# Output projection of attention: even token tiles in array rows 0 to 31, odd ones in rows 32 to 63

## The diff under test

Two neighbouring tiles are transposed back together, as 64 columns into 64 rows, so that the even tile lies in rows 0 to 31 and the odd one in rows 32 to 63. Wo is loaded twice, once into each set of rows. In the first three chunks the projection of all four tiles is issued at key tile 10, where before it was two at 10 and two at 12; even tiles go to one bank and odd ones to another. ScalarE scales the two banks one after the other behind one semaphore. In the last chunk each half is still done at its old place, with its two tiles in two banks. The waits on the load semaphore go from 64 to 80 for the extra load.

```diff
         biasneg = ar("biasneg", [P, 2 * NG])
-        wo_sb = ar("wo_sb", [NH * HD, D])
+        wo_sb = ar("wo_sb", [2 * NH * HD, D])
         bob = ar("bob", [P, D])
...
         x2T = ar("x2T", [P, KD, CW])
-        onT = ar("onT", [NH * HD, CW])
+        onT = ar("onT", [2 * NH * HD, CW // 2])
         arena.close()
...
+        def rows_at(b):
+
+            return slice(NH * HD * b, NH * HD * b + NH * HD)
+
         def act_bank(n):
...
-        O_THIS, O_LAST, BACK_AT, WO_AT = (2, 4), (0, 4), (0, 7), ((0, 10), (0, 12))
+        O_THIS, O_LAST, BACK_AT, WO_AT = (2, 4), (0, 4), (0, 7), (0, 10)
         XN_AT, Q_AT = ((0, 9), (0, 11)), ((1, 3), (1, 6))
...
             sp.dma_start(bob[:, :], bo.partition_broadcast(P)).then_inc(s_gate, 16)
-            sp.dma_start(wo_sb[:, :], Wo).then_inc(s_rwts, 16)
+            for b in range(2):
+                sp.dma_start(wo_sb[rows_at(b), :], Wo).then_inc(s_rwts, 16)
             sp.dma_start(rw_sb[:, :, :], rw.rearrange("(k p) e -> p k e", p=P)).then_inc(s_rwts, 16)
...
-            def scale_wo(c, half, bank):
-
-                act.wait_ge(s_W, 2 * c + half + 1)
+            def scale_wo(c, odd, bank):
+
+                act.wait_ge(s_W, c + 1)
                 act.wait_ge(s_x2st, 16 * (c + 1))
                 at_least(act, s_X, KD * c)
-                nc.scalar.activation(x2[:, 2 * half:2 * half + 2, :], ps[:, bank, :].rearrange("p (t d) -> p t d", d=D), ACT.Copy,
+                nc.scalar.activation(x2[:, odd:CT:2, :], ps[:, bank, :].rearrange("p (t d) -> p t d", d=D), ACT.Copy,
                                      scale=tg[:, 0:1]).then_inc(s_wt, 1)
...
                 ts = part_tiles(c, half)
-                a, b = P * ts[0], P * ts[-1] + P
-                take(onT[:, a:b], ps[0:NH * HD, bank, a:b], s_Nt)
+                a, b = P * (ts[0] // 2), P * (ts[-1] // 2) + P
+                take(onT[:, a:b], ps[0:2 * NH * HD, bank, a:b], s_Nt)
...
                         take_N(c - 1, 0, next_bank())
-                    if c > 0 and (r, kt) in WO_AT:
-                        scale_wo(c - 1, WO_AT.index((r, kt)), next_bank())
+                    if c > 0 and (r, kt) == WO_AT:
+                        for odd in range(2):
+                            scale_wo(c - 1, odd, next_bank())
                     if c + 1 < NC and (r, kt) in XN_AT:
...
-                dve.wait_ge(s_W, 2 * LAST + half + 1)
+                dve.wait_ge(s_W, LAST + half + 1)
                 dve.wait_ge(s_xb, LAST + 1)
                 t = CT * LAST + UQ * half
-                nc.vector.scalar_tensor_tensor(xs[:, t:t + UQ, :], ps[:, bank, :].rearrange("p (t d) -> p t d", d=D), tg[:, 0:1], xs[:, t:t + UQ, :],
+                nc.vector.scalar_tensor_tensor(xs[:, t:t + UQ, :], ps[:, bank:bank + 2, 0:D], tg[:, 0:1], xs[:, t:t + UQ, :],
                                                ALU.mult, ALU.add).then_inc(s_x1, 1)
...
                 pe.wait_ge(s_on, o_part(c, 1, half) + 1)
-                for t in part_tiles(c, half):
-                    last = nc.tensor.transpose(ps[0:NH * HD, bank, P * t:P * t + P],
-                                               on[:, t, :, :, :].rearrange("p g h d -> p (g h d)"), ident)
+                for t in part_tiles(c, half)[::2]:
+                    a = P * (t // 2)
+                    last = nc.tensor.transpose(ps[0:2 * NH * HD, bank, a:a + P],
+                                               on[:, t:t + 2, :, :, :].rearrange("p t g h d -> p (t g h d)"), ident)
                 last.then_inc(s_N, 1)
-            def wo(c, half, bank):
-
-                pe.wait_ge(s_Nt, part_of(c, half) + 1)
-                for t in range(UQ * half, UQ * half + UQ):
-                    last = mm(ps[:, bank, D * (t % 2):D * (t % 2) + D], onT[:, P * t:P * t + P], wo_sb[:, :], start=True, stop=True)
+            def wo(c, tiles, banks):
+
+                for i, t in enumerate(tiles):
+                    a = D * (i // 2)
+                    last = mm(ps[:, banks[t % 2], a:a + D], onT[rows_at(t % 2), P * (t // 2):P * (t // 2) + P], wo_sb[rows_at(t % 2), :],
+                              start=True, stop=True)
                 last.then_inc(s_W, 1)
...
                         transpose_back(c - 1, 0, next_act((s_Nt, c)))
-                    if c > 0 and (r, kt) in WO_AT:
-                        half = WO_AT.index((r, kt))
-                        wo(c - 1, half, next_act((s_wt, 2 * (c - 1) + half + 1)))
+                    if c > 0 and (r, kt) == WO_AT:
+                        pe.wait_ge(s_Nt, c)
+                        even = next_act((s_wt, 2 * (c - 1) + 1))
+                        wo(c - 1, range(CT), (even, next_act((s_wt, 2 * c))))
                     if c + 1 < NC and (r, kt) in XN_AT:
...
                     if (u, kt) == HALF_WO:
-                        wo(LAST, 0, next_dve((s_x1, LAST + 1)))
+                        pe.wait_ge(s_Nt, LAST + 1)
+                        both = next_dve((s_x1, LAST + 1))
+                        wo(LAST, range(0, UQ), (both, both + 1))
                     if (u, kt) == HALF_B1:
...
             transpose_back(LAST, 1, 4)
-            wo(LAST, 1, 5)
+            pe.wait_ge(s_Nt, LAST + 2)
+            wo(LAST, range(UQ, CT), (5, 6))
             transpose_x2_half(1, 0)
...
```

More of the change, by code:

```diff
@@ L460, in add_rb @@
             def add_rb(c):
-                pool.wait_ge(s_rwts, 64)
+                pool.wait_ge(s_rwts, 80)
                 pool.wait_ge(s_lgr, 2 * (c + 1))
@@ L1048, in _ @@
                     nc.vector.tensor_scalar(bob[:, :], bob[:, :], tg[:, 0:1], None, ALU.mult).then_inc(s_bob, 1)
-            dve.wait_ge(s_rwts, 64)
+            dve.wait_ge(s_rwts, 80)
             for u in range(UNITS):
@@ L1443, in _ @@
             pe.wait_ge(s_bf, 1)
-            pe.wait_ge(s_rwts, 64)
+            pe.wait_ge(s_rwts, 80)
             place_max(0)
```

## What the kernel has to compute

```python
# x [1, 2048, 256], ctx [1, 1601, 256]; 8 heads of 4; 8 experts, 512 tokens each
q, k, v = split_heads(layernorm(x) @ Wq + bq), split_heads(ctx @ Wk + bk), split_heads(ctx @ Wv + bv)
attn = softmax(einsum('bhqd,bhkd->bhqk', q, k) / sqrt(32))
o = merge_heads(einsum('bhqk,bhkd->bhqd', attn, v))        # [1, 2048, 32]
x = x + tanh(g_xattn) * (o @ Wo + bo)                      # Wo [32, 256]
xf = layernorm(x).reshape(2048, 256)
G, idx = top_k(softmax(xf @ router_w + router_b).T, 512)   # each expert picks 512 tokens
eo = relu(xf[idx] @ w1 + b1) @ w2 + b2                     # w1 [8, 256, 1024], w2 [8, 1024, 256]
x = x + tanh(g_ffn) * zeros.at[idx].add(eo * G)
```

## Where the time went without the edit

| | |
|---|---|
| median time | 618.95 us |
| profiled execution, its own time | 620.54 us |
| span of the profile | 618.7 us |
| busy over the span: TensorE, VectorE, ScalarE | 542.8, 436.3, 397.9 us |
| mean granted TensorE clock | 0.932 of full speed |
| 140 to 150 us: TensorE, VectorE, ScalarE busy; clock | 9.79, 7.02, 8.54 us; 1.00 |
| 275 to 310 us: TensorE, VectorE, ScalarE busy; clock | 33.52, 32.08, 30.69 us; 1.00 |
| 352 to 360 us: TensorE, VectorE, ScalarE busy; clock | 2.87, 2.75, 2.48 us; 0.63 |

### One profiled run, no edit

The page is one execution under the profiler, slowest core; times in us unless marked ns, Lnnn a source line. Parts: engine busy times, 40 slices in busy tenths (PEclk is TensorE's granted clock), DMA queues, the critical chain, the costliest instruction groups (busy, mean ns, idle before and its releaser), DMA issues.

```text
span 618.7 us, 12507 instructions
## 1 busy us (share of the span) xinstructions
PE 542.8 (88%) x4895; PEld 327.1 (53%) x4895; DVE 436.3 (71%) x797; ACT 397.9 (64%) x771; POOL 194.3 (31%) x192
## 2 busy tenths in 40 slices
PE   5787899999999899999999833389999999999991
PEld 4432333334343343443334423269889898898981
DVE  4987969997889968899893256735766867666630
ACT  2565788997988879889888700044655646556641
POOL 4047134001600336000292020230724526437224
PEclk9976999999999999999999955569999999999997
DMA  7600000000000000000000050011735546346123
GB/s 272 225 2 1 1 1 2 3 1 37 2 35 2 2 35 1 37 1 2 35 35 2 35 169 1 17 52 42 192 98 111 152 121 139 102 103 163 17 26 34
DMA packets 23758, 35.75 MB, mean 58 GB/s; under 512 B 3443, under 2 KB 16148, under 8 KB 23572
## 3 DMA queue, kind: packets, MB, share of 16 engines
q1 hardware_dynamic: 17556, 26.56, 13.0%
q0 software_dynamic: 6144, 8.39, 7.8%
HBM read 26.56 MB, written 8.39 MB: 56 GB/s over the span
## 4 chain that ended last, share of the span: by engine, by line
PE 69%; DVE 13%; ACT 5%; issue 4%; POOL 2%; DMA 0%; POOLq 0%; DVEq 0%; ACTq 0%
PE ps L1556 15%; PE ps L1563 15%; PE ps L1370 13%; DVE mquart L968 8%; PE ps L1357 7%; PE ps L1336 6%; ACT probs L703 2%; PE ps L1272 2%; PE ps L1394 2%; PE ps L1515 2%; PE ps L1412 1%; PE ps L1529 1%; PE ps L1538 1%; ACT osb L612 1%; ACT xf L625 1%
## 5 line engine op out<-in xcount | busy, mean ns | idle before, releaser
L968 DVE TENSOR_REDUCE mquart<-ps 128x2 f32<-128x802 f32 x256 | 242.2, 989 | 38.9 <-PE ps L1336 35.5
L703 ACT ACTIVATE probs<-ps 128x512 f32<-128x512 f32 (+1 forms) x416 | 222.5, 599 | 24.6 <-PE ps L1357 21.9
L1370 PE MATMUL ps<-probs,vp 128*32 128x256 f32 (+1 forms) x1664 | 133.9, 394 | 4.2 <-ACT osb L612 4.2
L1336 PE MATMUL ps<-kpad,qrows 64*128 64x401 bf16 x512 | 91.3, 344 | 7.3 <-DVE mquart L968 4.5
L1212 DVE TENSOR_TENSOR h1l<-hf,h1h 128x512 fp32r<-128x512 f32 x64 | 44.2, 690 | 73.2 <-ACT hf L815 73.1
L1357 PE MATMUL ps<-qfull,kpad 64*128 64x256 bf16 (+1 forms) x832 | 88.7, 275 | 2.1 <-ACT xf L625 0.6
L814 ACT ACTIVATE h1h<-ps,b1T 128x512 fp32r<-128x512 f32 x64 | 43.9, 686 | 63.7 <-PE ps L1556 63.6
L1563 PE MATMUL ps<-w2h,h1h 128*128 128x256 f32 x256 | 73.8, 288 | 1.4 <-DVE h1l L1212 0.7
L1563 PE MATMUL ps<-w2l,h1h 128*128 128x256 f32 x256 | 72.4, 283 | 0.0
L1563 PE MATMUL ps<-w2h,h1l 128*128 128x256 f32 x256 | 72.3, 282 | 0.0
L582 POOL DMA_INDIRECT out<-eo,idx_put x32 | 54.8, 1714 | 29.3 <-ACT eo L824 20.1
(11 more groups left out here) (173 smaller groups left out, 663.8 us busy)
## 6 DMA issues: line engine op xcount, KB each, us to landing
w1raw<-in_L_ffn_w SPq DMA_DIRECT2D x16, 512.0 KB, 4.3
w2raw<-in_L_ffn_w SPq DMA_DIRECT2D x16, 512.0 KB, 5.2
xs<-in_x SPq DMA_DIRECT2D x4, 512.0 KB, 7.6
ctx_sb<-in_ctx SPq DMA_DIRECT2D x3, 512.0 KB, 5.7
out<-xs SPq DMA_DIRECT2D x3, 512.0 KB, 2.7
x_rows<-x SPq DMA_DIRECT2D x3, 512.0 KB, 2.7
b2b<-in_L_ffn_b SPq DMA_DIRECT2D x1, 1024.0 KB, 12.0
out<-xs SPq DMA_DIRECT2D x2, 256.0 KB, 2.0
```

Of the source, the lines that this page charges most:

```text
L703: nc.scalar.activation(out_p, ps[0:w, next_bank(), :], ACT.Exp, scale=float(SCALE)).then_inc(s_ex, 1)
L968: nc.vector.tensor_reduce(mquart[:, u % 2, t, a, :, kq], ps[:, b:b + 2, 0:MAXW], AX.X, ALU.max).then_inc(s_mr, 1)
L1336: last = mm(ps[:, bank + b, 0:MAXW], qrows[band(b), g, q:q + P], kpad[band(b), g, a, lo:lo + MAXW], start=True, stop=True)
L1370: last = mm(ps[32 * hh:32 * hh + 32, PV, 0:UW], vp[0:w, kt, g, hh, :], probs[0:w, step % PROBS, hh, :], start=(kt == 0), stop=(kt == NKT - 1))
```

## A guess before measuring

TensorE was taken as the limit; three chunks (2.9 to 4.0), the last chunk's first half (0.4 to 0.6) and tail (0.6 to 1.1) gave 3.9 to 5.8 us, after charges about 3.7: 615.2 us, 8 in 10 within 612.6 to 619.2.

## Timing with the edit

The edit hardly moved the run time (-0.36%).

The kernel after takes 616.89 us (median of 22 runs, 614.65 to 617.87) against 619.0 before (22 runs, 616.15 to 620.93): a ratio of 0.9964, interval 0.9951 to 0.9977, or 1.4 to 3.0 us less. The forecast was 615.2 us in 612.6 to 619.2; it moved the forecast way, by 2.1 us instead of 3.8. At 0.36% it is "within 0.5%", which had been given 0.40, and not "faster by over 0.5%", which had been given 0.53. The fastest executions (616.15 and 614.65 us) differ by 1.50 us, the slowest (620.93 and 617.87) by 3.06.

The account below looks back on a forecast made before the run.

Parts of the forecast that it names:

- That float32 matmuls in different row sets overlap, weight loads included: Projection: even and odd tiles in different array rows overlap; without weight-load overlap four tiles need 1.44 us, fully paired 1.07.
- the forecast 0.7 to 1.07: Projection of four tiles, per chunk: 0.7 to 1.07 us less than the 2.14 us on the chain.
- That TensorE's saved time would shorten the three chunks: First three chunks: TensorE time saved mostly shortens the kernel, 0.95 to 1.3 us each, 2.9 to 4.0 in all.
- 9.79 us of TensorE's work in 10: From 140 to 150 us, first stretch with the projection: TensorE is the limit, against 8.54 for ScalarE, 7.02 for VectorE.
- The charge for scalings in a row: Per chunk 0.2 to 0.4 us lost: two 0.69 us scalings precede the next exponentials, TensorE having only three banks.
- The transposes: Transposes back, per chunk: two instead of four, about 0.27 us less of 0.54.
- The tail: Exposed projection (2.08 us) and transposes (0.41) at the end: 0.6 to 1.1 us less, transposed-tile copy half as long.
- the first half of the last chunk: First half of the last chunk: saves 0.4 to 0.6 us.

## Afterwards

### Why the forecast had the direction, and missed most of the size in three chunks

**The main cause of the measured 2.1 us is the last chunk.** There nothing waits on ScalarE's three banks: VectorE reads the projection. Its first half got 0.42 us shorter (22.28 to 21.86 us); with only that chunk's tiles put back on one set of rows it was 22.29 again. In its second half the way from ScalarE's last copy of the attention output to the residual fell from 4.42 to 2.88 us; with the tiles put back it was 3.69. Of these 1.54 us some are luck of the clock: the unpaired projection ran at the half clock (2.08 us), the paired one at the full clock (0.72 us). In a profile in which the same paired tail fell into the half clock (0.50), the projection took 1.25 us and the way 3.39. Both at the half clock, the tail gives 4.42 - 3.39 = 1.03 us. With 0.31 us from chunks 0 to 2 the stretches make 0.31 + 0.42 + 1.03 = 1.76 us, inside the measured 1.4 to 3.0. At the full clock no profile has the unpaired tail; with the 1.07 us that two unpaired tiles take elsewhere, an estimate is 4.42 - 2.08 + 1.07 - 2.88 = 0.53 us, and 1.26 in all. How often either kernel meets the fall there was not counted, so how the 2.1 us divide between pairing and clock stays open. The run times alone are too coarse for this: with the last chunk's tiles put back the kernel took 617.51 us against 616.89.

**That float32 matmuls in different row sets overlap, weight loads included, was right.** Four tiles now take the 1.13 us that two took; eight weight loads span 0.76 us where four spanned 0.72. On the chain a chunk's projection fell from 1.06 + 1.07 = 2.13 us to 1.15, 0.98 less, near the upper end of the forecast 0.7 to 1.07. The Trainium skill, "TensorE: Matmul & The Clock Gate", Part 3, says that small matmuls in distinct row groups run concurrently and that their weight loads overlap with matmuls of other groups; the trace agrees.

**That TensorE's saved time would shorten the three chunks was the step that failed.** The forecast took 2.9 to 4.0 us there, less 0.2 to 0.4 per chunk for scalings in a row. Measured: 0.31 us in all, and in chunks 0 and 1 the stretch around the projection even grew from 23.55 to 23.60 us, although TensorE was busy 0.66 us less in it (22.78 and 22.12). Of the projection's 0.98 us per chunk 0.65 came back as two waits around it. The paired projection writes two of the three banks that TensorE hands to ScalarE in rotation. So TensorE waits 0.36 us ahead of it (0.19 in chunk 2), until the exponential of the same key tile has emptied the second bank, and 0.29 us behind it, until the first is scaled; from the placing of the maxima to ScalarE's next copy of the attention output it was busy 7.80 of 7.80 us before, and after, 7.20 of 7.85. With only the even tiles projected, one behind the other into one bank, the projection took nearly as long (1.07 us for 1.15) and the stretch fell from 23.60 to 23.08 us. Of these 0.52 us 0.08 can be the shorter projection, so the second bank's price is 0.44 to 0.52 us, about half of the saving. The Trainium skill, "TensorEngine Tiling (Array Packing)", section "Restrictions and Gotchas", says that different row tiles write to different PSUM banks; this kernel does so, and the 0.36 us of wait ahead of its projection come with the second bank.

**The other half could not be had either.** Even with one bank the stretch is only 0.47 us under that of before, although TensorE projects for 1.07 instead of 2.13 us; with all of the projection but one matmul of 8 columns left out and both banks kept, it was 22.82 us, only 0.73 under. The forecast read 9.79 us of TensorE's work in 10 as TensorE alone being the limit. The chain of before already passed through ScalarE behind the second projection: 1.09 and 0.40 us of exponentials. How this half divides between ScalarE's work and further bank waits was not separated; it is not ScalarE's work alone, as shortening one of its copies from 0.60 to 0.18 us in the kernel after changed nothing (23.61 us).

**The charge for scalings in a row was of the right size for the wait that it meant, and that was not the whole loss.** It counted the wait behind the projection, 0.2 to 0.4 us, found as 0.29, and not the one ahead of it, 0.36 us, which needs no scaling at all, only a second bank. Gathering four tiles at one place is not to blame: with pairs at two places the stretch was 24.31 us and the kernel took 619.79 us, since each pair waited for two banks (two more ScalarE instructions may have a share in that). Nor is the place: at key tile 12 the stretch stayed at 23.60 us.

**The transposes gave less than forecast.** Two instead of four were to save 0.27 us per chunk. On the chain of chunk 0 they went from 0.54 to 0.34 us, and the three stretches that hold them gave 0.21 us together (0.12, -0.03 and 0.12), where 0.8 was in the sum.

**The tail was about right:** 0.6 to 1.1 us and a shorter copy were forecast, 1.03 came at the half clock on both sides. For the first half of the last chunk 0.4 to 0.6 were forecast and 0.42 came.

**That the time lies in the range is no proof of the mechanism.** The terms of the forecast less its charge give 2.7 to 5.2 us, around 3.95, and the forecast took 3.7; 2.9 to 4.0 of the 3.9 to 5.8 us ahead of the charge stood in the three chunks that gave 0.31. The range reached up to 619.2 us, over the time before, so a kernel that gained nothing (619.0 us) would have been inside it too.

### What to carry to other kernels

Side-by-side matmuls save the engine's time, and here the second set of rows took another bank: before counting the saving, count the turns of the bank rotation, and look up which reader has to finish for each. Here a saving paid in full where a consumer waited for nothing but this result, as in the tail, and vanished where producer and consumer take turns on three banks, even though the producer looked 98% busy. When spans of two profiles differ by more than the measured gain, compare stretches between landmarks, each with its granted clock.

### What the runs showed of the hardware that was not expected

A serial projection of four tiles from 32 rows, 1.96 us long, was followed by a fall of the granted clock to half in each of the first three chunks; the first ended at 142.33 us, and the clock was 1.00 up to there, 0.96 from 142.3 to 144.2 us and 0.50 from 144.2 to 145.2. Behind the other two it was 0.50 from 224 to 227 us and 0.51 from 301 to 304. The stretches from placing to placing were 25.94, 27.21 and 20.85 us against 23.60, 23.60 and 18.56, and the kernel took 626.77 us. Neither two serial lumps of 1.13 us, as before the change, nor the paired one of 1.13 us did that: they ran at a granted clock of 1.00. The waits around the lump (0.36 us ahead, 0.29 behind) are the same in the kernel after, so they alone did not make the clock fall either. So the pairing may be worth more than its own microsecond wherever the matmuls would otherwise stand in one lump; as two-tile lumps from one set of rows ran at 1.00, it takes the longer lump; whether one as long, spread over two sets, would bring the fall too was not tried.

At the half clock the projection of two tiles takes 2.08 us unpaired and 1.25 paired; at the full clock 1.07 and 0.72, which is 0.60 and 0.67 of the serial time. Four tiles in one place take 1.13 us paired and 1.96 serial, 0.58 of it.
